# Attention with a ternary feed-forward on eight cores: front turns, one block copy, the burst's values step and the output projection rearranged

### What is the reference?

```python
xn = layernorm(x)                                  # x: 2 x 8192 x 1024, f32
# attention: 16 heads of 64; keys and values from xn reduced by a conv of width 3, stride 2
q = xn @ q_w.T + q_b
xd = depthwise_conv(xn, conv_w, stride=2, pad=1) + conv_b
k, v = xd @ k_w.T + k_b, xd @ v_w.T + v_b          # 4096 rows
a = softmax(q k^T / 8) v ; att = a @ out_w.T + out_b
# feed-forward 1024 -> 4096 -> 1024 with ternary weights
w_t = sign(w) * (|w| > 0.5 * mean|w|)              # of w_up and w_down
h = gelu((xn / (rms(xn) + 1e-8)) @ w_up_t.T)
f = (h / (rms(h) + 1e-8)) @ w_down_t.T
y = x + att + f
```

### Which lines change?

It turns the halo rows after the second query product and makes their statistics after all four copies of unit 0; turns unit 1 in pairs after query products 6 and 7; starts ScalarE with one logarithm; moves VectorE's last four conversions from step 110 to step 113; puts the values step of a burst's step behind the burst; lets the first down product wait for each converted tile on its own; and runs the output projection over eight banks and eight row tiles in place of four.

```diff
@@ -35,6 +35,8 @@
 NPT = 6
 NTWB = 3
 NTERN = 64
+NYT = 8
+OUT_BANK = (0, 1, 2, 3, 6, 7, 4, 5)
 NBLK = G * NQT
 NPAIR = NBLK * KVG // 2
 CPB = KVG // 2
@@ -116,6 +118,7 @@
 VL = visit_order()
 ABS_NO = {v: 1 + sum(w[0] == "A" for w in VL[:v]) for v in range(len(VL)) if VL[v][0] == "A"}
 TERN_NO = {v: 1 + sum(w[0] == "C" for w in VL[:v]) for v in range(len(VL)) if VL[v][0] == "C"}
+DOWN_NO = {VL[v][2]: TERN_NO[v] for v in TERN_NO if VL[v][1] == 1}
 LOAD_NO = [sum(w[3] == VL[v][3] and w[4] for w in VL[:v + 1]) for v in range(len(VL))]
 NBURST = 45 + 32 + 32
 ACT_SQUARES = 14
@@ -299,7 +302,7 @@
     attnF = sb("attnF", [128, 6 * NQ], BF16)
     wdn_b = sb("wdn_b", [128, 25 * D], BF16)
     tiles = twb + hb + [hacc, obc] + st_a
-    yt = [twb[2], tbx, hacc, hb[0]]
+    yt = [twb[2], tbx, hacc, hb[0], hb[1], hb[2], hb[3], hb[4]]
     xo = twb[0:2]
 
     pW3 = es.enter_context(nc.psum_tensor("pw3", [128, 1024], F32))
@@ -362,7 +365,7 @@
     p_up, a_g, a_sq, v_acc, p_ss, a_l2, a_e2, v_rms, v_r2 = (
         sem(n) for n in ("p_up", "a_g", "a_sq", "v_acc", "p_ss", "a_l2", "a_e2", "v_rms", "v_r2"))
     g_xo, p_dn, v_y0, v_y, p_out, v_out = (sem(n) for n in ("g_xo", "p_dn", "v_y0", "v_y", "p_out", "v_out"))
-    d_yt, d_y = sems("d_yt", 4), sems("d_y", 4)
+    d_yt, d_y = sems("d_yt", NYT), sems("d_y", NYT)
 
     SMALL = 6 * 16
 
@@ -499,11 +502,11 @@
             if t == 3:
                 e.wait_ge(p_dn, 8 * NOWN)
             e.wait_ge(d_yp[t % 2], 16 * (t // 2 + 1))
-            if t >= 4:
-                e.wait_ge(d_y[t % 4], 16 * (t // 4))
-            e.dma_start(out=yt[t % 4][:, :], in_=y_sc[t * 128:(t + 1) * 128, :]).then_inc(d_yt[t % 4], 16)
-        for b in range(4):
-            e.wait_ge(d_y[b], 16 * NOWN)
+            if t >= NYT:
+                e.wait_ge(d_y[t % NYT], 16 * (t // NYT))
+            e.dma_start(out=yt[t % NYT][:, :], in_=y_sc[t * 128:(t + 1) * 128, :]).then_inc(d_yt[t % NYT], 16)
+        for b in range(NYT):
+            e.wait_ge(d_y[b], 16 * (NOWN * QSUB // NYT))
 
     def visit_read(v):
 
@@ -671,10 +674,11 @@
         for t in range(NOWN * QSUB):
             u, j = divmod(t, QSUB)
             e.wait_ge(v_out, 2 * t + 2)
-            e.dma_start(out=sub_rows(y, u, SUB[j]), in_=yt[t % 4][:, :]).then_inc(d_y[t % 4], 16)
+            e.dma_start(out=sub_rows(y, u, SUB[j]), in_=yt[t % NYT][:, :]).then_inc(d_y[t % NYT], 16)
 
     def act_program(s):
         s.wait_ge(v_const, 1)
+        s.activation(lnd[:, :], epsln[:, 0:1], AF.Ln, bias=0.0, scale=1.0)
 
         def norm_halo():
             s.wait_ge(v_hag, 1)
@@ -937,8 +941,7 @@
         shift(0)
         for a in range(NB):
             evacuate(0, a)
-            if a == 1:
-                halo_stats()
+        halo_stats()
         v.wait_ge(p_ht, 1)
         v.tensor_copy(halo_t[:, :], pT[0][:, 0:G * NOWN]).then_inc(v_halo, 1)
         for u in (1, 2):
@@ -1129,15 +1132,15 @@
                     sum_squares(UPC.index(c), k)
                     if c == UPC[0]:
                         visit(NBURST + k - 1)
-            if c == UPC[0] + 1:
+            if c == UPC[0] + 4:
                 for vis in range(NBURST + FG // 2 - 1, len(VL)):
                     visit(vis)
         for i in range(2 * NOWN * QSUB):
             t, half = divmod(i, 2)
             v.wait_ge(p_out, i + 1)
-            v.wait_ge(d_yt[t % 4], 16 * (t // 4 + 1))
-            v.tensor_add(yt[t % 4][:, half * 512:half * 512 + 512], ps[i % 4][:, 0:512],
-                         yt[t % 4][:, half * 512:half * 512 + 512]).then_inc(v_out, 1)
+            v.wait_ge(d_yt[t % NYT], 16 * (t // NYT + 1))
+            v.tensor_add(yt[t % NYT][:, half * 512:half * 512 + 512], ps[OUT_BANK[i % 8]][:, 0:512],
+                         yt[t % NYT][:, half * 512:half * 512 + 512]).then_inc(v_out, 1)
 
     def pe_program(t):
         t.wait_ge(d_id, 16)
@@ -1210,10 +1213,11 @@
             turn(0, a)
         for og in range(G):
             query(0, og)
-            if og == 0:
+            if og == 1:
                 turn_halo()
-            if og >= 4:
-                turn(1, og - 4)
+            if og >= 6:
+                turn(1, 2 * og - 12)
+                turn(1, 2 * og - 11)
         for og in range(G):
             query(1, og)
         for a in range(NB):
@@ -1345,13 +1349,13 @@
             u, r = divmod(i, 8)
             j, half = divmod(r, 2)
             if fc == 0:
-                if i == 0:
-                    t.wait_ge(v_tern, NTERN)
-                else:
+                if i >= 1:
                     t.wait_ge(v_y, i)
                 if r == 0:
                     t.wait_ge(a_g, FG * (u + 1))
                 aux_free()
+            if i == 0 and fc < 19:
+                t.wait_ge(v_tern, DOWN_NO[fc])
             col = fc * QTS + j * 128
             for h in range(2):
                 ins = t.matmul(pF[h][:, 0:512], hT[h * 64:h * 64 + 64, col:col + 128],
@@ -1362,10 +1366,15 @@
 
         def out_rows(i):
             tt, half = divmod(i, 2)
-            if i < 4:
+            if i == 0:
                 t.wait_ge(a_e, NBLK * KVG)
-            else:
-                t.wait_ge(v_out, i - 3)
+            if i == 4:
+                t.wait_ge(v_y, 2 * NOWN * QSUB)
+            if i == 6:
+                t.wait_ge(v_raw, NBLK)
+                t.wait_ge(v_den, NBLK)
+            if i >= 8:
+                t.wait_ge(v_out, i - 7)
             if i == 0:
                 t.wait_ge(d_ow, 16)
                 t.wait_ge(d_af, 16)
@@ -1373,7 +1382,7 @@
             if i == 24:
                 t.wait_ge(v_att, NBLK)
             for dc in range(G):
-                ins = t.matmul(ps[i % 4][:, 0:512], att_cols(dc, tt * 128),
+                ins = t.matmul(ps[OUT_BANK[i % 8]][:, 0:512], att_cols(dc, tt * 128),
                                owT[:, dc * D + half * 512:dc * D + half * 512 + 512],
                                start=(dc == 0), stop=(dc == G - 1))
             ins.then_inc(p_out, 1)
@@ -1385,7 +1394,7 @@
             for k in range(dn_slots(c - 1), dn_slots(c)):
                 down(k)
             scores(2 * c + 3)
-            if c >= 1:
+            if c >= 1 and c not in UPC:
                 values(c - 1)
             for u in range(NOWN):
                 if c == R1C[u] + 1:
@@ -1395,6 +1404,7 @@
                 if c == UPC[u]:
                     for fc in range(FG):
                         up(u, fc)
+                    values(c - 1)
             for wi in range(2):
                 if c == THR[wi] - 1:
                     threshold(wi, c)
```

### What did one profiled run look like?

How to read it: one execution, slowest core, us unless ns; L and a number is a source line. 1 busy time by engine, 2 the same in 40 slices (tenths; PEclk the granted TensorE clock), 3 DMA queues, 4 the chain that set the end, 5 groups by cost and what they waited for, 6 DMA issues and landing times.

```text
span 1699.9 us, 36511 instructions; the slowest of 8 cores (1689.0 to 1699.9 us)
## 1 busy us (share of the span) xinstructions
PE 1534.9 (90%) x13308; PEld 590.9 (35%) x13372; DVE 808.1 (48%) x1044; ACT 1345.0 (79%) x1560; POOL 228.2 (13%) x335
## 2 busy tenths in 40 slices
PE   4899999976777896999999999999999999998987
PEld 2445444421222242333343333343333343332333
DVE  4568899638888587223124222324322423312333
ACT  3567787458999865999967999967999967899920
POOL 1111111210020002111110021110112100021011
PEclk9999999988999997999998999999999999999999
DMA  9997764795684135211210021111112204222037
GB/s 232 214 295 237 223 214 137 224 288 177 183 260 155 44 124 161 62 54 40 62 56 25 32 71 51 43 46 38 51 45 63 70 26 83 80 57 76 20 120 258
DMA packets 61348, 199.57 MB, mean 117 GB/s; under 512 B 8180, under 2 KB 19444, under 8 KB 59384
## 3 DMA queue, kind: packets, MB, share of 16 engines
q1 hardware_dynamic: 32584, 115.43, 22.6%
q0 software_dynamic: 28592, 81.81, 16.6%
HBM read 152.12 MB, written 45.09 MB: 116 GB/s over the span
## 4 chain that ended last, share of the span: by engine, by line
ACT 43%; PE 26%; issue 12%; DVE 9%; DMA 7%; ACTq 1%; SPq 1%; DVEq 0%; POOL 0%; POOLq 0%
ACT PTW L793 41%; PE pw L1339 12%; PE pw L1204 3%; PE pw L1192 3%; DMA xbuf<-x_rot 2%; PE pw L1180 2%; DVE stat L866 2%; DVE cacc L908 1%; PE pw L1376 1%; DVE stat L867 1%; DMA hb<-wdnT 1%; DMA recs<-rd 1%; PE pw L1275 1%; PE pw L1254 1%; PE pt L1162 1%
## 5 line engine op out<-in xcount | busy, mean ns | idle before, releaser
L793 ACT ACTIVATE PTW<-pw 128x1024 bf16<-128x1024 f32 x1024 | 978.7, 1022 | 47.7 <-PE pw L1256 41.5
L1254 PE MATMUL pw<-qT,ktg 64*128 64x512 bf16 x1024 | 392.5, 386 | 66.0 <-ACT PTW L793 64.0
L1256 PE MATMUL pw<-qT,ktg 64*128 64x512 bf16 x1024 | 395.4, 389 | 0.0
L1275 PE MATMUL pw<-PTW,vg 128*32 128x512 bf16 x4096 | 319.9, 390 | 17.7 <-DVE rd L1023 17.7
L1254 PEld LDWEIGHTS pw<-qT,ktg 64*128 64x128 bf16 x1024 | 94.2, 93 | 377.4 <-issue 344.7
L1339 PE MATMUL pw<-xf,wup 128*128 128x512 bf16 x1000 | 220.4, 379 | 3.7 <-ACT hT L801 2.1
L1357 PE MATMUL pw<-wdn_b,hT 64*128 64x512 bf16 x1600 | 219.7, 376 | 0.0
L1284 PE MATMUL pw<-PTW,ones_bf 128*32 128x512 bf16 x2048 | 201.5, 384 | 0.0
L1023 DVE COPY rd<-pw 128x512 f32<-128x512 f32 x32 | 22.1, 691 | 273.8 <-PE pw L1275 273.8
L632 POOL DMA_DIRECT2D recs<-rd x128 | 64.4, 509 | 613.6 <-DVE rd L1025 612.1
L801 ACT ACTIVATE hT<-pw 128x512 bf16<-128x512 f32 x128 | 76.0, 597 | 84.7 <-PE pw L1339 84.6
(11 more groups left out here) (134 smaller groups left out, 1513.4 us busy)
## 6 DMA issues: line engine op xcount, KB each, us to landing
xbuf<-x_rot SPq DMA_DIRECT2D x14, 2048.0 KB, 11.3
twb<-wdnT SPq DMA_DIRECT2D x28, 512.0 KB, 4.3
twb<-wupT SPq DMA_DIRECT2D x27, 512.0 KB, 8.0
hb<-wupT SPq DMA_DIRECT2D x24, 512.0 KB, 5.0
kt_sc<-kst POOLq DMA_DIRECT2D x16, 512.0 KB, 7.2
vp_sc<-vst POOLq DMA_DIRECT2D x16, 512.0 KB, 8.4
hb<-wdnT SPq DMA_DIRECT2D x16, 512.0 KB, 20.9
recs<-rd POOLq DMA_DIRECT2D x128, 64.0 KB, 1.9
```

Of the source, the lines that this page charges most:

```text
L793: s.activation(PTW[n % NPT][:, :], pW[n % 2][:, :], AF.Exp, bias=0.0, scale=SCALE).then_inc(a_e, 1)
L1254: t.matmul(pW[n % 2][:, 0:QTS], ktg[0:64, kc * 128:(kc + 1) * 128], qT[g % 2][0:64, col:col + QTS], start=True, stop=True)
L1256: t.matmul(pW[n % 2][:, 512:512 + QTS], ktg[64:128, kc * 128:(kc + 1) * 128], qT[g % 2][64:128, col:col + QTS], start=True, stop=True).the ...
L1275: ins = t.matmul(pNum[quad * 32:quad * 32 + 32, 0:QTS], vg[:, kc * 128 + quad * 32:kc * 128 + quad * 32 + 32], PTW[n % NPT][:, hd * 512:hd ...
```

### How fast was the old version?

| | before |
|---|---|
| median of three runs | 1699.98 us |
| profiled execution, its own time | 1701.41 us |
| its span, slowest core (all cores) | 1699.9 us (1689.0 to 1699.9) |
| mean granted TensorE clock | 0.974 to 0.979 of full speed |
| TensorE busy | 1534.9 us, 90% |
| ScalarE busy | 1345.0 us, 79% |
| VectorE busy | 808.1 us, 48% |
| DMA, mean over the span | 117 GB/s |
| 680 to 720 us: ScalarE / TensorE busy | 39.85 / 39.37 of 40 us |
| 1640 to 1700 us: TensorE / ScalarE busy | 50.31 / 0.00 of 60 us |
| 60 to 120 us: mean DMA busy share | 1.03 |

### Did it help?

Change in run time: -1.1%.

Over 21 runs of each kernel the changed kernel's median is 1691.05 us (1682.5 to 1797.12) and that of the kernel before 1714.89 us (1699.71 to 1860.86). The ratio is 0.9889, 95% interval 0.9857 to 0.9922: 1.1% faster, 19 us at 1700 us (13 to 24). Both medians hold runs in which some cores had a lower granted clock, while the ratio and the mean core spans over several runs leave out those in which that made a die over 1% longer, so the ratio is not the quotient of the medians. Kernels are compared here by ratio, by mean core span, or by the stretches of single cores.

The account below looks back on a forecast made before the run. ScalarE sets the attention loop's pace with TensorE nearly as full, so time was sought where both stand. Terms of 10.5, 3, 3.6 and 1.5 us sum to 18.6 us, giving 1681.5 us, range 1674 to 1689.

Parts of the forecast that it names:

- the largest term: Output projection at the end: eight banks and eight row tiles in place of four were to save 10.5 us.
- The values step behind each burst: Four feed-forward bursts: the values step placed behind runs beside ScalarE's table load, about 0.9 us each, 3.6 us in all.
- the block copy: Copy of block 6, made after four conversions while TensorE waits 10.8 us: putting the copy first gains only about 3 us.
- The front: Before the first projection: early logarithm hides a 1.28 us table load, halo statistics no longer delay transposed tiles; 1.5 us.
- eight banks fill the wait, worth 9 us: Output projection: TensorE, four half-rows ahead of VectorE on four banks, stands 6.97 us; eight fill the wait, 9 us.
- the late reload of a row tile: Output projection's last additions: twice as many row tiles take the late reload out, about 1.5 us more.
- The reason given for the small size: At the block copy: the spread scale's copy, needed by the first down product, stands behind the same conversions; only 3 us.
- waiting tile by tile on the conversions adds nothing: First down product: separate waits per converted tile gain nothing while the copy of the spread scale is late.
- The discount for DMA engines that are near full: In the front: near-full DMA engines and the second unit's later statistics, so only 1.5 us was kept.
- what was said of no gain: Transfer-bound end, front stall from later statistics, first down product waiting out conversions: little beyond the bursts' 3.6 us, 1695 us.

### Why the prediction's ratio held and its time and largest step did not

The forecast was 1681.5 us from 1699.98 (its terms, 18.6 us, give 1681.4), a ratio of 0.9891; the ratio measured is 0.9889 (0.9857 to 0.9922). The time measured, 1691.05 us, lies outside the range of 1674 to 1689, six of the 21 runs lie inside it, and none is as low as 1681.5. Two steps failed. One is the base: the range was laid around a median of three runs that happened to lie near the lowest time of the old kernel, while over 21 runs that kernel's own median is 1714.89, 14.9 us higher. The other is the largest term, the output projection, which gave less than half of what it was to give; with the other 5.5 us, which it gave once four row-tile loads were held back, the time would by estimate have been 1685.5, inside the range. The agreement of the ratio is partly luck: the terms that could be shown come to about 10 us, not 18.6.

**The main cause of the measured outcome.** Two moves carry most of what could be shown. The output projection with eight banks and row tiles took the end, from the last exponential on, from 76.7 to 72.0 us, and with that part alone put back it is 75.7 us. The values step behind each burst took the four bursts from 234.6 to 231.3 us, and put back ahead of them they take 234.3 us. The conversions behind the block copy are worth 2 us (44.4 us for their stretch with them put back, 42.3 with the change). The front is worth 0.4 to 1.1 us, no more than the scatter. That is about 10 us of the 17.4 us between the mean spans of the two profiles. Over several runs the mean core span fell by 14.4 to 16.1 us (1694.1 and 1695.8 us on two chips before, 1679.7 after), so some 4 to 6 us are the work of no step that was isolated. They would lie in the front and in the steps outside the bursts, three stretches in each of which the changed kernel and its variants differ by about 2 us, and their cause stays open.

**The output projection was to give 10.5 us and gave 3.7 to 4.7.** The mechanism was seen rightly in its first half: TensorE waits for banks, and eight of them let it run on. The failed step is "eight banks fill the wait, worth 9 us", which held VectorE's first addition where it was. From its first matmul to its last the projection went only from 64.8 to 62.2 us. The eight row tiles moved the addition. They let five loads of 512 KB start together where one did, just ahead of the last block's denominator exchange; the exchange took 5.5 us to land in place of 2.5, VectorE waited 9.29 us for it in place of 4.9, TensorE still stood 4.49 us, and the clock still fell after that stop. With the loads of the later tiles held until the exchange had landed, the stop was 1.57 us, the clock stayed up, the projection took 56.7 us and the end 66.5 us, 10.2 us less than before: the forecast size, once the loads are out of the way. The smaller part of the term, 1.5 us for the late reload of a row tile, held: behind the last matmul 9.2 us became 7.2.

The Trainium skill's page "DMA: Bandwidth & Descriptors" (section "Issuing engines are not separate DMA queues") says that transfers started by different engines run on the same 16 DMA engines and interleave. The trace agrees that queues are no shelter: behind loads on SyncE's queue a store and an exchange on GpSimd's took 7.9 us and 5.5 us to landing in place of 3.0 and 2.5. Its section "Queues, rings and completion order" has each engine turn between queues packet by packet. By the packet records the part store, issued at 1607.81 us, moved its first packets at 1611.6 us, when the last of the loads began at 1612.5; before the change it was issued at 1629.15 and moved them at 1630.3. So the two queues shared for the last microsecond only. Whether the store's packets stood ready and were passed over, or were ready late, the records do not tell.

**The block copy was to give 3 us and gave 2.** VectorE's last four conversions were moved behind the copy of block 6. The reason given for the small size held. The wait of 10.8 us for that copy vanished, and the first down product waited 5.4 us for the copy of the spread scale, queued behind the same four conversions. With the conversions one step later, behind that copy too, the stretch fell from 42.3 to 35.0 us. The prediction said that waiting tile by tile on the conversions adds nothing while that copy is late. That fits, as the first down product waited for the copy and not for a tile, but those waits were never run alone; once the copy is early, down products run from 656.9 us while conversions end at 663.6.

**The values step behind each burst was to give 3.6 us and gave 3.0 to 3.3.** It hides beside ScalarE's table load, and no stretch behind the bursts paid for it beyond the scatter.

**The front (halo rows later, unit 1 turned in pairs, one early logarithm) was to give 1.5 us and gave 0.4 to 1.1.** The queries start 2.5 to 3 us earlier. With the front put back the first exponential comes 0.4 to 1.1 us later than in five other kernels with the changed front. The discount for DMA engines that are near full was right in direction and too small.

**Of what was said of no gain, a part came about.** The loads of the row tiles did hold up the end, through the exchange, though not through the additions: once past the stop, TensorE runs its half-rows 1.73 us apart to the last. The first down product did wait for the conversions, though not for the converted tiles. The later statistics of the second unit cost nothing that shows at the first exponential.

### What carries over to other kernels?

More buffers free the consumer and also let their loads start sooner: ask which short transfer stands behind them, and hold back those that nobody needs yet. When work is moved behind one wait on an in-order engine, list what else is queued behind it; here one step further was worth 7.3 us where the move itself was worth 2. Where cores and runs scatter by more than a term, measure the term between fixed marks on every core, not by the time of the slowest.

### What did the runs show of the hardware?

A part store of 512 KB and an exchange of 256 KB on one queue, issued behind 2.6 MB of loads on another, landed in 7.9 and 5.5 us in place of 3.0 and 2.5; with four of the five loads held back they landed in 4.9 and 2.8. A TensorE stop of 4.49 us was followed by a granted clock of 0.62 in a window of five microseconds that began 1.7 us after the restart, while one of 1.57 us left it at 1.00. Two neighbouring cores of one die had a clock of 0.81 from about 75 to 238 us in one profile, core 3 with TensorE busy for 157.64 of the 161 us from 76 to 237, and reached the attention loop 17 to 18 us late, with the same program as the others.
